# A routed low-rank feed-forward kernel on one core: M for four batches at a time in 32x32 tiles, worked out between the chunks of W

### What is the reference?

```python
# x (8, 512, 2048), ids (8,), A (64, 2048, 16), B (64, 16, 2048); all float32 but ids
Bx = einsum('bni,bri->bnr', x, B[ids])          # rank 16
c  = einsum('bnr,bor->bno', Bx, A[ids])         # (8, 512, 2048)
base   = einsum('bnd,od->bno', c, W_base) + b_base
logits = einsum('bnd,ed->bne', c, W_gate)       # 8 experts
probs  = softmax(logits); the two largest, divided by their sum -> route_w
h      = einsum('bnd,erd->bner', c, A_ffn)
delta  = einsum('bner,eor->bno', h * route_w[..., None], B_ffn)
out = x + base + delta
```

### Which lines change?

- M is worked out in eight sets, each one quarter (512 columns) for four batches, into four PSUM banks. In a set the three bf16 parts of G are multiplied in 32-row tiles (12 matmuls of 32 x 128), where a strip of 32 rows holds G of two batches and a constant picks one and repeats it for the 8 experts; the experts' part is 16 float32 matmuls of 32x32 tiles. The stack of 96 rows and its copies are gone. M of four batches stays in SBUF.
- The first four sets, the first three batches' Bx and parts of their outputs stand between the chunks of W; the other four sets stand in batches 3 and 4.
- x lies in 12 slots of a quarter plus the freed places of W's ring and of A; its loads are ordered by need. Most stores are issued by GpSimd.
- A is gathered in two halves of the columns, over three queues.
- The routing has 8 steps in place of 18. The last output chunk goes in two halves. The loops are written out.

```diff
+STORE_ORDER = (quarters(0, 0, 1, 2) + quarters(1, 0, 1, 2) + quarters(2, 0, 1) + quarters(0, 3) + quarters(1, 3)
+               + quarters(2, 2, 3) + [(b, q) for b in range(3, BATCH) for q in range(QUARTERS)])
...
+RING, A_SLOT = (X_SLOTS, X_SLOTS + 1, X_SLOTS + 2), X_SLOTS + 3
+ALL_SLOTS = X_SLOTS + 4
+FIRST_LOADS = list(zip(quarters(0, 0, 1, 2, 3) + quarters(1, 0, 1, 2, 3) + quarters(2, 0, 1), range(10)))
+NEXT_LOADS = [((2, 2), RING[0]), ((2, 3), 10), ((3, 2), 11)]
...
+OUT_ORDER = (chunks(0, 0, 12) + chunks(1, 0, 12) + chunks(2, 0, 8) + chunks(0, 12, 16) + chunks(1, 12, 16)
+             + chunks(2, 8, 16) + [(b, c) for b in range(3, BATCH) for c in range(CH)])
...
+SETS = [(0, 0), (1, 0), (2, 0), (3, 0), (0, 1), (3, 1), (1, 1), (2, 1)]
...
+        m_sb = sb("m_sb", [P, ROUNDS, QUARTERS, STRIPS, QW])
+        w_ring = m_sb[:, 1, :, :, :]
...
+        m_bank = [out_ps] * 3 + [g_ps + [tok_ps, bx_ps]] + [out_ps] * 4
...
+        def gather_a(eng, b, index, columns, loaded):
             p = place(b)
-            eng.dma_start(a_raw[:, p:p + 1, :, :], A[bass.ds(index, 1)].rearrange("a p c r -> p a c r")).then_inc(a_loaded, 16)
-
-        def pack_a(c0, copy):
-
-            return copy(a_sb[:, c0:c0 + QC, :, :], a_raw[:, :, c0:c0 + QC, :].rearrange("p b c r -> p c b r"))
-
-        def stack_g(h, j, k, copy):
-
-            for s in range(SLOTS):
-                last = copy(g_stack[k * QUAD:(k + 1) * QUAD, s, bass.ds(h * (2 * QW) + j * QW, QW)],
-                            g_parts[s * QUAD:(s + 1) * QUAD, j, k, :])
-            return last
+            eng.dma_start(a_raw[:, p:p + 1, columns, :], A[bass.ds(index, 1), :, columns].rearrange("a p c r -> p a c r")).then_inc(loaded, 16)
...
+        def store_half(eng, h):
+            eng.wait_ge(out_ready, BATCH * CH + h)
+            eng.dma_start(out[BATCH - 1, QUARTERS - 1, :, QC - 1, half(h)], x_chunk(BATCH - 1, CH - 1)[:, half(h)]).then_inc(
+                [last_stored, half_stored][h], 16)
...
             sp.dma_start(eg_sb, EgT).then_inc(eg_loaded, 16)
...
+            load_w(1, 2)
+            load_b(0)
+            load_x(0, 0)
+            load_w(1, 3)
+            load_x(0, 1)
+            load_w(2, 0)
+            load_x(0, 2)
+            load_w(2, 1)
+            load_x(0, 3)
+            load_w(2, 2)
...
+            for (b, q), where in LATE_LOADS:
+                if where in RING:
+                    sp.wait_ge(w_used, (QUARTERS - 1) * QUARTERS + RING.index(where) + 1)
+                elif where == A_SLOT:
+                    sp.wait_ge(w_used, QUARTERS * QUARTERS)
+                else:
+                    sp.wait_ge(x_stored[X_SLOT[where]], 16 * X_TURN[where])
+                if q == 0 and b > 3:
+                    load_b(b)
+                load_x(b, q)
...
+            for b in POOL_GATHERS:
+                gather_a(pool, b, number[b], FIRST_HALF, a_pooled)
+
+            pool.wait_ge(a_first, 16)
+            for b in range(BATCH):
+                gather_a(pool, b, number[b], SECOND_HALF, a_later)
...
+            for k, (b, q) in enumerate(STORE_ORDER[:-SP_STORES]):
+
+                if k % QUARTERS == 0 and B_SLOTS < k // QUARTERS + 2 < BATCH:
+                    double_b(k // QUARTERS + 2)
+                slot = X_SLOT[b, q]
+                pool.wait_ge(out_ready, OUT_NUMBER[b, (q + 1) * QC - 1] + 1)
+                pool.dma_start(out[b, q], x_at[slot]).then_inc(x_stored[slot], 16)
+                stores[slot] += 1
...
+            high_g(0)
+            middle_g(0)
+            copy_m(0, 0)
+            high_g(1)
+            middle_g(1)
+            copy_m(1, 0)
+            copy_bx(0)
...
+            def split_g(q):
+
+                whole = g_ps[q % 2][:, :]
+                dve.wait_ge(g_high, q + 1)
+                dve.tensor_tensor(whole, whole, g_parts[q][:, 0, :], ALU.subtract).then_inc(g_rest, 1)
+                dve.wait_ge(g_middle, q + 1)
+                dve.tensor_tensor(g_parts[q][:, 2, :], whole, g_parts[q][:, 1, :], ALU.subtract).then_inc(g_ready, 1)
...
+                then(dve.tensor_tensor(apart[:, :, :, :], shift_sb[:, :, :].unsqueeze(2).to_broadcast(square),
+                                       shift_sb[:, :, :].unsqueeze(3).to_broadcast(square), ALU.subtract))
+                then(dve.tensor_tensor(ahead[:, :, :, :], apart[:, :, :, :],
+                                       ties[:, b % STRIPS, :, :].unsqueeze(1).to_broadcast(square), ALU.is_gt))
+                then(dve.tensor_reduce(rank_sb[:, :, :], ahead[:, :, :, :], AX_X, ALU.add))
...
+            def multiply_m(q, g):
+                n = SETS.index((q, g))
+                pe.wait_ge(g_ready, q + 1)
+                part = slice(q * QW, (q + 1) * QW)
+                for k in range(PARTS):
+                    for s in range(STRIPS):
+                        rows = slice(s * QUAD, (s + 1) * QUAD)
+                        pe.matmul(m_bank[n][s][:, :], fold_raw[rows, g, :], g_parts[q][rows, k, :], start=(k == 0), stop=False)
+                for s in range(STRIPS):
+                    for i in range(STRIPS):
+                        rows = slice(i * QUAD, (i + 1) * QUAD)
+                        j = (i + s) % STRIPS
+                        mm = pe.matmul(m_bank[n][s][j * QUAD:(j + 1) * QUAD, :],
+                                       hd_sb[rows, ROUNDS * s + g, :, :].rearrange("p e r -> p (e r)"), be_sb[rows, part],
+                                       start=False, stop=True)
+                mm.then_inc(m_done, 1)
...
-            def multiply_m(g, s, quarters):
-
-                for q in quarters:
-                    if q == 0:
-                        pe.wait_ge(hd_ready, g * (2 * SLOTS) + 2 * (s + 1))
-                    if s * QUARTERS + q >= 2:
-
-                        pe.wait_ge(m_ready, g * (SLOTS * QUARTERS) + (s * QUARTERS + q - 1))
-                    part = slice(q * QW, (q + 1) * QW)
-                    pe.matmul(m_ps[q % 2][:, :], hd_sb[:, s % 2, :, :].rearrange("p e r -> p (e r)"), be_sb[:, part],
-                              start=True, stop=False)
-                    pe.matmul(m_ps[q % 2][:, :], fold_cur[:, s % 2, :], g_stack[:, s % SLOTS, part],
-                              start=False, stop=True).then_inc(m_done, 1)
...
+            multiply_w(1, 2)
             pe.wait_ge(be_loaded, 16)
-            pe.wait_ge(act_stacked, QUARTERS)
-            pe.wait_ge(dve_stacked, QUARTERS)
-            multiply_m(0, 0, range(QUARTERS))
-            turn_z(0, 0)
-            with pe.Fori(0, ROUNDS) as g:
-                for s in range(SLOTS):
-
-
-                    more = partial(pe.If, g < ROUNDS - 1) if s == SLOTS - 1 else nullcontext
-                    gn = 0 if s == SLOTS - 1 else g
-                    multiply_out(g, s, range(0, 4))
-                    with more():
-                        multiply_b(gn, s + 1)
-                    multiply_out(g, s, range(4, 8))
-                    with more():
-                        multiply_head(gn, s + 1)
-                        multiply_m(gn, s + 1, range(0, 2))
-                    multiply_out(g, s, range(8, 12))
-                    with more():
-                        multiply_m(gn, s + 1, range(2, 4))
-                        turn_z(gn, s + 1)
-                    multiply_out(g, s, range(12, 16))
+            pe.wait_ge(hd_ready, 1)
+            multiply_m(0, 0)
...
+            multiply_out(0, 8, 12)
+            turn_z(1)
+            multiply_w(3, 2)
+
+            multiply_out(1, 0, 4)
+            multiply_b(2)
+            multiply_out(1, 4, 5)
+            multiply_head(2)
+            multiply_out(1, 5, 12)
+            turn_z(2)
...
+            for b, one, other in ((3, 0, 3), (4, 1, 2)):
+                multiply_out(b, 0, 4)
+                multiply_b(b + 1)
+                outputs_left(b, 3)
+                multiply_m(one, 1)
+                multiply_head(b + 1)
+                set_copied(one, 1, 1)
+                multiply_out(b, 4, 6)
+                set_copied(one, 1)
+                multiply_m(other, 1)
+                multiply_out(b, 6, 8)
+                multiply_out_behind(other, 1, b, 8)
+                multiply_out(b, 12, 13)
+                turn_z(b + 1)
+                multiply_out(b, 13, 16)
+            for b in range(5, BATCH - 1):
+                multiply_out(b, 0, 4)
+                multiply_b(b + 1)
+                multiply_out(b, 4, 5)
+                multiply_head(b + 1)
+                multiply_out(b, 5, 13)
+                turn_z(b + 1)
+                multiply_out(b, 13, 16)
...
+            multiply_out(BATCH - 1, 0, CH - 1)
+            for h in range(HALVES):
+
+                pe.wait_ge(out_ready, max(n for n in range(BATCH * CH - 1) if OUT_BANK[n] == LAST_BANKS[h]) + 1)
+                pe.matmul(out_bank[LAST_BANKS[h]][:, half(h)], m_sb[:, ROUNDS - 1, QUARTERS - 1, STRIPS - 1, (QC - 1) * P:QC * P],
```

(284 more changed lines are left out.)

492 lines of the change are left out of this document (225 added, 267 removed), and 3 rows, old and new, of the table OUT_BANK.

### What does the profiler show before the change?

The page is one execution under the profiler, slowest core; times in us unless marked ns, Lnnn a source line. Parts: engine busy times, 40 slices in busy tenths (PEclk is TensorE's granted clock), DMA queues, the critical chain, the costliest instruction groups (busy, mean ns, idle before and its releaser), DMA issues.

```text
span 265.9 us, 3157 instructions
## 1 busy us (share of the span) xinstructions
PE 255.8 (96%) x891; PEld 114.5 (43%) x891; DVE 145.8 (55%) x379; ACT 57.1 (21%) x99; POOL 5.1 (2%) x12
## 2 busy tenths in 40 slices
PE   7599999999998999999999999999999999999993
PEld 3244444444763354435435433443544444354441
DVE  0200303030436478838857893884788388478884
ACT  0300808171634023002202300220220022022000
POOL 0000000000000000000000000000000000000000
PEclk9999999999997999999999999999999999999999
DMA  6999999999999998743389989989999993732676
GB/s 225 262 408 344 369 356 372 403 363 420 420 419 409 419 420 357 302 174 159 158 314 409 383 316 392 375 373 330 423 423 399 428 406 160 316 158 114 277 303 253
DMA packets 16251, 88.47 MB, mean 333 GB/s; under 512 B 2194, under 2 KB 4594, under 8 KB 6770
## 3 DMA queue, kind: packets, MB, share of 16 engines
q1 hardware_dynamic: 14978, 87.76, 83.5%
q10 hardware_dynamic: 1264, 0.61, 0.8%
HBM read 54.80 MB, written 33.55 MB: 332 GB/s over the span
## 4 chain that ended last, share of the span: by engine, by line
PE 93%; DMA 2%; SPq 2%; issue 1%; DVE 1%; ACT 0%
PE out_ps L498 42%; PE m_ps L436 21%; PE m_ps L478 11%; PE bx_ps L454 11%; PE m_ps L480 3%; PE tok_ps L464 3%; DMA x_sb<-A 2%; PE tok_ps L442 1%; PE bx_ps L486 1%; SPq L183 1%; SPq L158 1%; PE tok_ps L509 1%; DMA ids_sb<-ids 0%; DVE x_sb L399 0%; ACT zt_sb L305 0%
## 5 line engine op out<-in xcount | busy, mean ns | idle before, releaser
L399 DVE SCALAR_TENSOR_TENSOR x_sb<-out_ps,bias_sb,x_sb 128x512 f32<-128x512 f32 x128 | 94.0, 749 | 43.9 <-PE out_ps L498 36.0
L498 PE MATMUL out_ps<-zt_sb,m_sb 128*128 128x512 f32 x128 | 58.1, 596 | 0.9 <-ACT zt_sb L305 0.9
L436 PE MATMUL m_ps<-x_sb,a_m 128*128 128x512 f32 x128 | 55.4, 593 | 3.1 <-DVE a_m L162 3.1
L498 PE MATMUL out_ps<-zt_sb,a_m 128*128 128x512 f32 x128 | 57.4, 595 | 0.0
L436 PEld LDWEIGHTS m_ps<-x_sb,a_m 128*128 128x128 f32 x128 | 24.2, 190 | 34.4 <-issue 34.1
L498 PEld LDWEIGHTS out_ps<-zt_sb,a_m 128*128 128x128 f32 x128 | 23.8, 190 | 29.9 <-issue 28.9
L498 PEld LDWEIGHTS out_ps<-zt_sb,m_sb 128*128 128x128 f32 x128 | 23.6, 190 | 30.3 <-issue 29.0
L478 PE MATMUL m_ps<-be_sb,hd_sb 128*128 128x512 f32 x64 | 34.7, 625 | 0.0
L454 PE MATMUL bx_ps<-x_sb,b_sb 128*32 128x512 f32 x256 | 29.1, 595 | 0.0
L321 DVE TENSOR_TENSOR g_rest<-m_ps,g_parts 128x512 f32<-128x512 f32 x4 | 2.8, 692 | 45.2 <-ACT g_parts L280 45.2
L285 ACT ACTIVATE g_stack<-g_parts 32x512 bf16 x32 | 20.1, 628 | 0.8
(11 more groups left out here) (52 smaller groups left out, 97.6 us busy)
## 6 DMA issues: line engine op xcount, KB each, us to landing
x_sb<-xT SPq DMA_DIRECT2D x32, 1024.0 KB, 12.2
out<-x_sb SPq DMA_DIRECT2D x24, 1024.0 KB, 6.7
x_sb<-WT SPq DMA_DIRECT2D x16, 1024.0 KB, 7.6
out<-x_sb SPq DMA_DIRECT2D x15, 512.0 KB, 2.6
x_sb<-EgT SPq DMA_DIRECT2D x1, 1088.0 KB, 9.4
b_raw<-B SPq DMA_DIRECT2D x8, 128.0 KB, 7.5
be_sb<-BeT SPq DMA_DIRECT2D x1, 1024.0 KB, 15.0
x_sb<-A SPq DMA_DIRECT2D x5, 128.0 KB, 3.7
```

Of the source, the lines that this page charges most:

```text
L399: dve.scalar_tensor_tensor(out=x_sb[:, s, c, :], in0=out_ps[c % OUT_BANKS][:, :], scalar=bias_sb[:, c:c + 1], in1=x_sb[:, s, c, :], op0=AL ...
L436: mm = pe.matmul(m_ps[j][:, :], a_cols[:, c, :], w_ring[:, s, i, :], start=(c == 0), stop=(c == CH - 1))
L498: pe.matmul(out_ps[c % OUT_BANKS][:, :], m_sb[s % 2][:, c * P:(c + 1) * P], zt_sb[:, s % 2, :], start=True, stop=True).then_inc(out_done, 1)
```

### How long did it take before?

| what | us |
|---|---|
| time, median of 3 (267.35 to 271.0) | 269.42 |
| the profiled execution's span | 265.9 |
| TensorE (PE) busy | 255.8 (96%) |
| VectorE (DVE) busy | 145.8 (55%) |
| ScalarE (ACT) busy | 57.1 (21%) |
| DMA: bytes moved, mean rate | 88.47 MB, 333 GB/s |

### What was expected?

The prediction took TensorE to bound the kernel, at 93% of the chain that ended last. From 269.4 us it subtracted 18 for M and 3 for small gains and added 2 for waits: 250 us, range 243 to 260.

### What happened to the run time?

Run time went down by 8.8%.

The kernel after takes 245.55 us (median of four, 244.28 to 246.21) beside 269.46 us for the kernel before: a ratio of 0.912, 95% interval 0.907 to 0.917. That is faster by 23.9 us; 250 us, with 243 to 260, had been forecast. The profiled execution took 245.26 us, its span is 243.6 us.

The account below looks back on a forecast made before the run.

Parts of the forecast that it names:

- M: eight sets, 36 us, become 18: M on TensorE: eight sets at some 4.5 us each, 36 us, were to take 2.2 us each, saving 18 us.
- shorter head product, halved gather, smaller last piece: Head product, gather of A and last output piece: together they may give 3 us more.
- waits for x and among W's chunks: TensorE may wait for x in batches 5 to 7 and in first-batch bubbles among W's chunks: 2 us allowed.
- the new set: M of four batches: towards 1.6 us if all sixteen tiles overlap, 4.2 if only four; 2.2 us taken as estimate.
- The old M: M's two lines in the kernel before: 0.95 + 0.22 us per batch's quarter, eight sets 36 us.
- That M is on the path: TensorE is 93% of the chain that ended last; M's two lines hold 11% and 3% of it, about 37 us.
- G, which the forecast took to stay as it is: G on TensorE: with outputs and Bx three quarters of the chain, claimed to stay unchanged.
- 20 us of DMA per batch: A batch's 8.4 MB at 419 GB/s takes 20 us, against 18.5 us of TensorE for a batch without M.
- The way to no gain: Tiles overlap only by fours, and stores on GpSimd and loads hold TensorE up: the kernel ends near 268 us.

### Why the kernel became faster, and where the forecast was right or wrong

The direction and the range were right. What made the kernel faster is the overlap of small tiles on TensorE, which bounds it: a set of M (four batches, 512 columns) costs 1.83 us instead of 4.4 us, and with only its 16 float32 tiles replaced by four float32 matmuls over all rows and columns the kernel took 264.2 us, 18.6 us more. That is most of the 23.9 us gained.

| step of the forecast | forecast, us | measured, us |
|---|---|---|
| M: eight sets, 36 us, become 18 | -18 | 37.0 to 8 x 1.83 = 14.6: -22.4 |
| shorter head product, halved gather, smaller last piece | -3 | -1.3, +1.6, 0: about 0 |
| waits for x and among W's chunks | +2 | 0 |
| waits around the first batch, not counted | 0 | -1.4 |
| time, from 269.4 | 250 | 245.55 |

The measured terms come from one profiled execution of each kernel. They add up to -23.5 us; the two spans differ by 22.3 us and the median times by 23.9 us, so such a sum is good to a microsecond or two.

- M was mis-sized by 4.4 us. For the new set the forecast reckoned with 1.6 us if all sixteen tiles overlap and 4.2 us if only four do, and took 2.2; it measured 1.83, which makes 3 us in eight sets. At 0.86 us each, what one matmul over all rows and columns takes here, sixteen float32 matmuls are 13.8 us one after the other; they took 1.07 us together, 12.9 times less. The Trainium skill (TensorE: Matmul & The Clock Gate, "Measured speedup vs the span model") gives sixteen such tiles 10.6 times; the trace agrees that all sixteen overlap, and shows somewhat more.
- The old M was priced at 36 us and held 37.0 us of the chain. In the later batches of the kernel before M took 4.4 us a batch, but in the first batch 6.1 us, because TensorE's granted clock was at half from about 79.1 to 82.5 us. Three pieces of that chain, and one of the 1 us stretches (PEclk is the third number from the end):

```profile
79.22 0.42 PE m_ps L480
79.64 1.71 PE m_ps L478 x2
81.34 0.43 PE m_ps L480
```
```profile
80.00:81.00 1.00, 1.00 (x2) 0.15 (x1) 0.86 (x5) 0.27 (x1) 0.00 (x0) 0.50 1.03 397
```

  So 1.7 of the 22.4 us in the table's first row are a drop of the clock in that execution of the kernel before, not the tiles.
- That M is on the path held. TensorE was 93% of the chain before and after, and when M's float32 part was made longer by 2.4 to 2.6 us a set, 19 to 20.5 us in all, the time rose by 18.6 us: hardly any of it hid in waits.
- G, which the forecast took to stay as it is, did not quite: its line on the chain went from 55.4 to 57.5 us. The granted clock was at half from about 12.7 to 16.1 us, and the first 40 records took 19.1 us instead of 17.3. This is the same loss as the +1.6 us in the next point.
- The 3 us of small gains did not come. The gates' product with the selecting matrix did shrink from 1.72 to 0.43 us. The last output chunk in two halves gained nothing that shows: from the end of the last matmul to the end of the span it is 4.2 us before and 4.1 us after. The gather of A in two halves cost time. G's first 40 matmul records end at 31.0 us, where 12.09 + 40/128 x 55.42 = 29.4 us had been the mark before. GpSimd issues the second halves from 6.95 us on, and the copy that makes them ready for G starts at 19.22 us; G's third chunk of W can't start before it. In the profiled execution the half clock took up the time until then; at full clock, with the warm-up made longer, TensorE waited 2.10 us there and the 40 records ended at 30.7 us all the same. With the first halves issued by SyncE and ScalarE alone this copy started at 20.26 us, TensorE waited 3.82 us for it, and the kernel took 247.3 us. With A gathered whole the 40 records end at 28.5 us and the kernel took 243.2 us, 2.4 us less. About half of that goes with the clock, an estimate: the one execution of the kernel after whose mean granted clock was 1.00 took 244.28 us, and the three such executions with A gathered whole took 242.68 to 243.33 us.
- The waits allowed for did not come either. The forecast set 20 us of DMA per batch at 419 GB/s against 18.5 us of TensorE. But DMA moves 405 to 420 GB/s from 20 to 100 us, where the kernel before had fallen to 285 between 95 and 125 us; from 200 to 220 us its share is down to 0.54. That x has more places, and that part of the stores go out while W is still in use, would explain it; no run takes these two back. TensorE was busy for 20.00 us in every stretch of 20 us from 20 to 220.
- The waits of TensorE in the kernel before around its first batch, 0.9 us for z and 0.45 us for the head, are gone too; the forecast did not count them.
- The way to no gain that the forecast named, tiles that overlap only by fours while stores and loads hold TensorE up, would have shown 3.5 us per float32 part and a TensorE that waits. The part took 1.07 us, and TensorE did not wait from 20 to 220 us.

That 250 came within 2% of 245.55 is in part luck: the small gains that did not come (3 us) were set against waits that did not come either (2 us).

### What carries over to other kernels?

Where TensorE is the bound and a product's stationary matrix is block-diagonal, cut it into 32x32 tiles. One such product fills four of the sixteen places of 32 rows by 32 columns; do four products at once, each shifted by one place and with a bank of its own for its output, and all sixteen are filled: here sixteen tiles took 1.07 us, one whole matmul 0.86. Before work is split to start an engine earlier, look at when the second part arrives: here G's third chunk had to wait for a copy that started at 19.2 to 20.3 us in every profile with A in halves, so an earlier first half only bought a wait. Look at several executions before you put down an early event to an edit: the same first pack started anywhere from 8.5 to 11.6 us with its gathers unchanged. Give the gain of a tile scheme two bounds from rows of the same kernel, and let one run with whole matmuls settle it.

### What did the runs show of the hardware?

Matmuls on different tiles did not wait for the program's order. With the three bf16 matmuls of one row tile issued one behind the other, ahead of the next tile's, the first matmuls of all four tiles still started within 0.03 us, and twelve matmuls took 0.78 us, as with the tiles interleaved (0.76). The Trainium skill (TensorE: Matmul & The Clock Gate, "The mechanism") says that matmuls start and end strictly in program order; the starts in this trace differ, and the measurement decides. The ends are modelled by the profiler, so they decide nothing.

TensorE's granted clock stood at half (1.2 of 2.4 GHz) in single stretches. In the kernel after this was between about 12.7 and 16.1 us, behind an idle stretch of 4.09 us; with a longer warm-up, in an execution without that idle stretch, it was full there. With the first halves of A issued by SyncE and ScalarE alone it averaged 0.65 between 22 and 26 us, behind a wait of 3.82 us. In the kernel before, 3.11 us of idle ahead of G had left it full, yet it stood at half from about 79.1 to 82.5 us, behind short matmuls and a wait of only 0.45 us. So an idle stretch goes with some drops and not with all, and the same kernel doesn't show the drop in every execution: the mean granted clock of the four executions of the kernel after was 0.993, 0.983, 0.989 and 1.00, and the last took the shortest time, 244.28 us.
